# A hybrid layer on eight cores: the first stretch in another order, and the head mask on ScalarE

## The chip, the cores and the metric

One Trainium2 chip, eight NeuronCores on two dies (cores 0 to 3 and 4 to 7). All eight run the same program, on data of their own. Within a core, TensorE, VectorE, ScalarE, GpSimd and SyncE each work off their own list of instructions in order and meet at semaphores; 16 DMA engines move data for all of them. The metric is the device time of the slowest core in microseconds (us).

## The reference

Input is `hidden` of shape (2, 1024, 128). The kernel computes, per sequence, three blocks one after the other: a gated recurrent block (a), a mixture block with attention and four experts (f), a block with Fourier sums (b), and the mixture once more for the rows that a core returns. The change touches the first block only. Cut to what matters:

```python
x = layernorm(hidden)                       # 128 channels, 16 heads of 8
ctrl = x @ W_ctrl + b_ctrl                  # update, angle, candidate, q, k, v, alpha, beta, gate
q, k, v = (silu(causal_conv4(t)) for t in (q_in, k_in, v_in))
q, k = q / norm_per_head(q), k / norm_per_head(k)
alpha, beta = sigmoid(a_in), sigmoid(be_in)
for t in range(1024):                       # per head, S is 8 x 8
    delta = v[t] - S.T @ k[t]
    S = alpha[t] * S + beta[t] * outer(k[t], delta)
    read[t] = S.T @ q[t]
    vec = u[t] * rotate(vec @ W_block) + (1 - u[t]) * c[t]
out = (concat(rmsnorm(read), rmsnorm(vec)) @ W_out + b_out) * sigmoid(gate_in)
```

## The kernel before

Four cores share a sequence of 1024 tokens: each computes it whole in the first blocks and only its own 256 rows in the last. Block a cuts the sequence into 8 segments of 128 tokens and each segment into 8 chunks of 16 tokens (C = 16, 64 chunks in all). Partitions hold (segment, head) lanes for the chunk work.

The first stretch prepares all chunks at once. TensorE transposes the normed rows, projects them and convolves q, k and v as four shifted products with weights already multiplied by the taps (`CWT`, L1412 on GpSimd, from `CBC`, the taps in every partition). VectorE forms products of keys with later keys of the same chunk, in three groups of pairs (`pair_products`, L538 to L549, on `PAIR0` to `PAIR2`); TensorE sums them per head (`head_sums`, L651). GpSimd forms the same products of queries with keys in the same buffers afterwards. The decays within a chunk (`GAM`, a chain of 16 short products at L1435) are scaled by the rate `QF` = beta / |k|^2 (L1443). VectorE multiplies key sums with decays (`LA`, L1144), forms `ZK` (L1152) and solves the keys by 15 dependent pairs of products and subtractions (L1158, L1159), and decays the query sums into `PA`. `W0` (L1448), `VX` (L1454) and `QD` (L1460) are GpSimd's scalings of keys, values and queries. TensorE turns `WX`, `VX`, `KX` by transposes (`turned`, L684), ScalarE copies them (`WT`, `VT`, `KT`).

The recurrence then runs over 63 chunk steps on VectorE (`step`, L1223 and L1226). For each segment, ScalarE masks the keys by chunk (`keys_by_chunk`, L979), TensorE makes two 128 x 512 maps (L772), and VectorE masks them by head (`maps_masked`, L1189), sums them (L1195, L1196) and spreads them (L1202); TensorE sums per head (`steps_of_segment`, L779). The work for segment g + 1 stands between the steps of segment g. Between the steps stand also the inputs of a tree over the vector part (`tree_input`) and, from step 36, the pieces of the reads (`read_piece`). GpSimd meanwhile solves the rates of the reads (`solve_rates`, L1357, L1358, started when all of `PA` is there) and then runs the tree (`fold`, `unfold`).

The order on each engine is written out by hand. SyncE issues all the loads of the start; TensorE, ScalarE, VectorE and GpSimd wait for the seven loads of `a_loaded`, the last of which is the output bias `about`. Semaphores `a_full` and `a_read` count the PSUM banks written and read in the order of TensorE's products; names like R_KEYS are such counts.

## Time and profile before

| | us |
|---|---|
| median of 3 runs | 472.29 (472.23 to 487.45) |
| profiled execution, its own time | 469.6 |
| its span (slowest core, 4) | 467.8 |
| spans of the eight cores | 461.4 to 467.8 |

| engine | busy us | share of the span |
|---|---|---|
| TensorE, products | 336.8 | 72% |
| VectorE | 319.2 | 68% |
| ScalarE | 254.1 | 54% |
| GpSimd | 214.3 | 46% |

No engine is busy throughout: the stages have different limits. Block a ends at about 202 us. In its first 91 us the chain goes through loads, TensorE, ScalarE, GpSimd and then VectorE; from 91 to 170 us it is VectorE's steps with what stands between them. In the profile, SPq and ACTq are the queues of SyncE and ScalarE, L12 is line 12 of the kernel, and PE, DVE, ACT and POOL are TensorE, VectorE, ScalarE and GpSimd.

### The profile page before, as it was taken

The numbers are of one execution on the slowest core, as the hardware profiler recorded it, in microseconds if no ns is written. First come the engines' busy times: TensorE is split into PE (matmuls) and PEld (weight loads), VectorE is DVE, ScalarE is ACT, GpSimd is POOL, SyncE is SP. The second block draws the span as 40 slices with busy tenths as digits, with TensorE's granted clock in tenths as the row PEclk, the third lists the DMA queues.
The fourth block names the chain that finished last, engine by engine and source line by source line (L and its number), as shares of the span: only waits on it lengthen the run. The fifth ranks groups of instructions, "written<-read, shape, count | busy, mean of one in ns | idle before, by whom it ended". The sixth has DMA issues, their size and how long they took to land.

```text
span 467.8 us, 6864 instructions; the slowest of 8 cores (461.4 to 467.8 us)
## 1 busy us (share of the span) xinstructions
PE 336.8 (72%) x2398; PEld 196.0 (42%) x2398; DVE 319.2 (68%) x751; ACT 254.1 (54%) x488; POOL 214.3 (46%) x287
## 2 busy tenths in 40 slices
PE   0499956535575759863788999799997685738676
PEld 0244543213353549842121222256755472624455
DVE  3487798699979977888389744557237977503644
ACT  1147653703474454455799899765444316338551
POOL 7417969699699697031494444400000220225400
PEclk9999985866685555796599999999999798559969
DMA  7311112540533358105860000000000001651000
GB/s 184 81 29 49 27 34 45 110 150 0 147 80 90 97 142 209 50 1 181 250 200 2 1 1 1 1 0 1 0 0 2 0 1 34 186 136 41 1 2 11
DMA packets 27484, 30.19 MB, mean 65 GB/s; under 512 B 3466, under 2 KB 23610, under 8 KB 27322
## 3 DMA queue, kind: packets, MB, share of 16 engines
q1 hardware_dynamic: 25578, 22.94, 18.7%
q10 hardware_dynamic: 1872, 6.82, 5.6%
q8 instruction: 19, 0.31, 0.3%
q14 instruction: 15, 0.12, 0.1%
HBM read 19.74 MB, written 7.38 MB: 58 GB/s over the span
## 4 chain that ended last, share of the span: by engine, by line
DVE 35%; PE 29%; ACT 16%; issue 7%; DMA 6%; POOL 3%; SPq 2%; ACTq 0%; POOLq 0%; DVEq 0%
ACT PX L2259 7%; PE PS L2104 5%; PE PS L2097 4%; DVE DEN L2423 3%; PE PS L2123 3%; PE PS L2085 3%; DMA about<-a_bout 3%; DVE PS L1159 2%; DVE PRD L1158 2%; DVE VW L1223 2%; DVE VW L1226 2%; PE PS L677 2%; PE PS L2057 2%; POOL GAM L1435 2%; DMA RB<-rates_d 2%
## 5 line engine op out<-in xcount | busy, mean ns | idle before, releaser
L2259 ACT ACTIVATE PX<-PS 128x1024 f32<-128x1024 f32 (+3 forms) x112 | 85.5, 955 | 15.6 <-PE PS L2057 12.9
L1980 POOL TENSOR_TENSOR PX<-PX,maskf 128x256 f32<-128x256 f32 (+1 forms) x48 | 44.0, 942 | 33.9 <-ACT PX L2259 33.9
L2085 PE MATMUL PS<-PX,VA 128*32 128x512 f32 (+9 forms) x640 | 54.3, 435 | 4.7 <-POOL PX L1980 4.2
L2057 PE MATMUL PS<-QS,KS 64*128 64x512 bf16 (+9 forms) x320 | 37.7, 308 | 15.7 <-DMA QS<-qs_d 8.2
L779 PE MATMUL PS<-PRD,same_head 128*128 128x512 f32 x16 | 14.7, 1016 | 32.2 <-DVE PRD L1202 32.2
L2057 PEld LDWEIGHTS PS<-QS,KS 64*128 64x128 bf16 x320 | 12.1, 96 | 56.9 <-ACT PX L2259 33.5
L2423 DVE RECIPROCAL DEN<-DEN 128x512 f32<-128x512 f32 (+1 forms) x12 | 33.8, 2820 | 0.4
L1742 POOL TENSOR_TENSOR TKV<-QKF,VF 128x260 f32<-128x260 f32 x1 | 1.2, 1205 | 65.9 <-DVE QKF L1685 65.9
L998 ACT ACTIVATE LQK<-PRD 32x256 f32<-32x256 f32 x32 | 13.3, 415 | 33.1 <-DVE PRD L1210 32.9
L2422 DVE LOAD_MASK_SELECT DEN<-PS x12 | 0.2, 14 | 44.6 <-PE PS L2085 44.2
L1980 POOL TENSOR_TENSOR PX<-PX,mask_own 128x128 f32<-128x128 f32 x32 | 14.5, 469 | 23.5 <-ACT PX L2259 22.8
L2097 PE MATMUL PS<-HT,fw 128*128 128x512 f32 (+1 forms) x54 | 23.4, 579 | 2.2 <-ACT HT L507 1.8
L2085 PEld LDWEIGHTS PS<-PX,VA 128*32 128x32 f32 x640 | 14.5, 112 | 22.5 <-POOL PX L1980 11.7
L677 PE MATMUL PS<-HT,CWT 128*128 128x512 f32 (+3 forms) x48 | 23.4, 644 | 0.0
L794 PEld LDWEIGHTS PS<-QW,LQK 128*128 128x128 f32 x128 | 22.4, 263 | 0.0
L794 PE MATMUL PS<-QW,LQK 128*128 128x32 f32 x128 | 21.9, 325 | 0.0
L2475 DVE SCALAR_TENSOR_TENSOR X<-PS,wts,X 128x96 f32<-128x96 f32 x32 | 9.5, 316 | 17.9 <-PE PS L2123 17.3
L1972 POOL TENSOR_TENSOR VA<-QKV,rrms 128x256 f32<-128x256 f32 x8 | 5.0, 654 | 34.1 <-DVE rrms L2360 34.1
L547 POOL TENSOR_TENSOR PAIR<-CY 128x1024 f32<-128x1024 f32 (+15 forms) x16 | 20.5, 1318 | 0.0
L779 PEld LDWEIGHTS PS<-PRD,same_head 128*128 128x128 f32 x16 | 3.6, 280 | 34.2 <-DVE PRD L1202 34.2
L1357 POOL TENSOR_TENSOR XL<-PA,LA 128x120 f32<-128x120 f32 (+7 forms) x15 | 15.0, 1003 | 4.9 <-issue 3.8
L988 ACT ACTIVATE VW<-VW,head_in_four 128x64 f32<-128x64 f32 x32 | 8.5, 338 | 15.6 <-DVE VW L1226 15.6
(357 smaller groups left out, 911.1 us busy)
## 6 DMA issues: line engine op xcount, KB each, us to landing
RB<-rates_d ACTq DMA_DIRECT2D x13, 512.0 KB, 4.7
KS<-ks_d SPq DMA_DIRECT2D x16, 128.0 KB, 3.0
QS<-qs_d SPq DMA_DIRECT2D x16, 128.0 KB, 3.1
KS<-ks_d SPq DMA_DIRECT2D x8, 256.0 KB, 4.1
RB<-rates_d SPq DMA_DIRECT2D x3, 512.0 KB, 7.7
ks_d<-QP SPq DMA_DIRECT2D x4, 384.0 KB, 2.6
LQK<-CY SPq DMA_DIRECT2D x16, 64.0 KB, 2.6
rates_d<-PA SPq DMA_DIRECT2D x1, 1024.0 KB, 4.5
```

The costliest lines, as they stand in the source:

```text
L547: last = eng.tensor_tensor(to[:, :, first[s]:first[s] + C - later], side[:, :, later:C], bcast(keys[:, :, s], 2, C - later), ALU.mult)
L677: last = pe.matmul(PS[:, k, skip:CH], CWT[:, 4 * n + j, :], HT[:, t + skip - back_by:t + CH - back_by], start=(j == 3), stop=True, skip_gr ...
L779: pe.matmul(PS[:, STEP_BANK[g % 2], :], same_head[:], LANE_MAPS.rearrange("p i c -> p (i c)"), start=True, stop=True).then_inc(steps_full, 1)
L794: last = pe.matmul(to, SB[:, 1 - g % 2, HALF * u + i], QW[:, :, tokens(g * NC + HALF * u + i)], start=False, stop=True, skip_group_check=True)
L1357: link(eng.tensor_tensor(pv, bcast(PA[:, :, r:C, r], 3, r), bcast(LA[:, :, r, 0:r], 2, n), ALU.mult))
L1980: pool.tensor_tensor(block, block, bcast(L.mask[:], 1, 2 * halves), ALU.mult).then_inc(L.probs_masked, 1)
L2057: last = pe.matmul(PS[:, 2 * (u % DEPTH) + side, at:at + w - c0], KS[g][rows, pair, kt * P:(kt + 1) * P], QS[g][rows, pair, qc * w + c0:(q ...
L2085: last = pe.matmul(PS[32 * h:32 * h + 32, SCORES_BANKS + it % 2, c0:w], VA[g][:, kt, h, :], px[:, i % 2, at:at + w - c0], start=(kt == 0), ...
L2097: last = pe.matmul(PS[:, bank + m, 0:w], fw[:, col + m * P:col + (m + 1) * P], HT[:, c * CH:c * CH + w], start=True, stop=True)
L2104: last = pe.matmul(PS[:, bank + m, 0:w], fmid[:, first + k, m * P:(m + 1) * P], h, start=(k == 0), stop=(k == len(parts) - 1))
L2259: act.activation(tile(PX[u % PDEPTH][:]), tile(PS[:, k:k + 2, :]), ACT.Exp).then_inc(L.probs_ready, 1)
L2423: link(v.reciprocal(DEN[:, 0:w], DEN[:, 0:w]))
```

## The change

Loads: SyncE's list becomes X in two halves with a semaphore each, then the small constants and the alpha and beta weights; the output weights and the two broadcast biases follow under a semaphore of their own, `a_late`. ScalarE issues the taps (as one row), the unit matrix and the projection weights. The taps reach all partitions through three matmuls with a row of ones, and VectorE instead of GpSimd multiplies them into the weights. Centering runs in two halves.

TensorE's order becomes: angles, alpha and beta, key convolution, two update projections, squares, first key sums, two candidate projections, query convolution, the two later key sums, value convolution. GpSimd forms all query products ahead of `VX`; the fill of `PA` moves to its start. On VectorE, `w_consts` and the scaling of the output weights go behind the key products, the scaling of `fw` goes to ScalarE; the third group of own decays goes behind the maps of segment 0. The key masks of segment 0 are made from PSUM ahead of the copies. The head mask of segments 1 to 7 is four ScalarE operations, `masked_maps`.

```diff
-            for dst, src in ((aw, a_w), (awab, a_wab), (asm, a_small), (awout, a_wout)):
+                sp.dma_start(X[:, t, :], x.rearrange("(t p) d -> p t d", p=P)[:, t, :]).then_inc(x_loaded[c], 16)
+            for dst, src in ((asm, a_small), (awab, a_wab)):
                 sp.dma_start(dst[:], src).then_inc(a_loaded, 16)
-            sp.dma_start(CBC[:].rearrange("p n d -> p (n d)"), a_conv.partition_broadcast(P)).then_inc(a_loaded, 16)
-            sp.dma_start(abog[:], a_bog.partition_broadcast(P)).then_inc(a_loaded, 16)
-            sp.dma_start(about[:], a_bout.partition_broadcast(P)).then_inc(a_loaded, 16)
+            sp.dma_start(awout[:], a_wout).then_inc(a_late, 16)
+            sp.dma_start(abog[:], a_bog.partition_broadcast(P)).then_inc(a_late, 16)
+            sp.dma_start(about[:], a_bout.partition_broadcast(P)).then_inc(a_late, 16)
...
+            pe.wait_ge(ones_set, 1)
+            pe.wait_ge(eye_loaded, 32)
+            for n in TAP_ORDER:
+                pe.matmul(PS[:, TAP_BANK + n, :], ones[0:1, :], tap_row[:, 4 * n * D:4 * (n + 1) * D],
+                          start=True, stop=True).then_inc(rows_spread, 1)
...
+            pe.wait_ge(a_loaded, FIRST_LOADED)
...
+                        last = pe.matmul(PS[g * H:(g + 2) * H, AB_BANK, w * ST:(w + 1) * ST], awab[:, 2 * w + e, :],
                                          HT[:, t:t + ST], start=(e == 0), stop=(e == 1))
             last.then_inc(a_full, 1)
-            for col, _ in PAIRS[3:]:
+            convolved(0, 0)
+            convolved(0, 1)
+            pe.wait_ge(cwt_ready, 3)
+            for col, _ in PAIRS[1:3]:
                 pair(col)
             pe.wait_ge(ones_set, 3)
...
-                pair_group_summed(i, False)
-            convolved(2)
-
-            pe.wait_ge(wx_ready, 1)
-            pe.wait_ge(rate_ready, 1)
+            pair_group_summed(0, False)
+            pe.wait_ge(a_read, R_AB)
+            for col, _ in PAIRS[3:]:
+                pair(col)
+            pe.wait_ge(a_read, R_UPDATES)
+            convolved(1, 0)
+            convolved(1, 1)
+            pair_group_summed(1, False)
+            pair_group_summed(2, False)
+            convolved(2, 0)
+            convolved(2, 1)
+
```

```diff
             pair_group_summed(0, True)
+            pe.wait_ge(tokens_ready, 2)
+            pair_group_summed(1, True)
             banks.all_read()
-            pe.wait_ge(pool_scaled, 2)
+            pe.wait_ge(pool_scaled, POOL_VX)
...
             pe.wait_ge(kx_ready, 2)
             pe.wait_ge(pa_copied, PAIR_GROUPS[1][-1] + 1)
             turned(KX, 1, KEY_TURN[1])
-
-            pe.wait_ge(tokens_ready, 2)
-            pair_group_summed(2, True)
 
...
+            pe.wait_ge(kt_ready, 3)
             maps_of_segment(0)
+            pe.wait_ge(tokens_ready, 2)
+            pair_group_summed(2, True)
             maps_of_segment(1)
...
+            act.dma_start(tap_row, a_conv.unsqueeze(0)).then_inc(eye_loaded, 16)
+            act.dma_start(ident[:], eye).then_inc(eye_loaded, 16)
+            act.dma_start(aw[:], a_w).then_inc(a_loaded, 16)
+            for g in range(NCH):
+                act_sqrt(act, ask, stat[:, g * TPC:(g + 1) * TPC])
...
+                first = PS[:, KEY_TURN[u], :].rearrange("p (d l) -> p d l", l=P)[:, :, 0:H]
+                for i in range(HALF):
+                    last = act.activation(KM[:, 0, u, i].rearrange("p (h d) -> p d h", d=HD)[:, 0:HD // 2], first,
+                                          ACT.Copy, scale=in_quarter[:, i:i + 1])
+                if u:
+                    last.then_inc(keys_masked, 1)
                 act.activation(lanes_of(KT, u)[:, 0:HD // 2],
                                PS[:, KEY_TURN[u], :].rearrange("p (d l) -> p d l", l=P), ACT.Copy).then_inc(tokens_ready, 1)
 
             pair(ANG[:], 4, ACT.Identity, ANG_BANK)
-            act.wait_ge(taps_ready, 3)
+            reads.next()
+            link(act.activation(ALP[:], PS[:, AB_BANK, 0:ST], ACT.Sigmoid, bias=bias(S_BAB)))
+            act.activation(BET[:], PS[:, AB_BANK, ST:2 * ST], ACT.Sigmoid, bias=bias(S_BAB + 1)).then_inc(a_read, 1)
+            act.wait_ge(taps_ready, 2)
             convolved(0)
 
-            act.wait_ge(taps_ready, 5)
+            act.wait_ge(cwt_ready, 3)
             act.wait_ge(a_read, R_KEYS)
...
+            act.wait_ge(keys_stage, KEYS_TRIG)
+            act.activation(SIN[:], SIN[:], ACT.Sin)
+            act.activation(COS[:], COS[:], ACT.Sin)
+            act.wait_ge(pool_scaled, POOL_GAM)
+            act.activation(NG0[:].rearrange("p (c s) -> p c s", s=C), GAM[:, :, 0:C, 0], ACT.Copy,
+                           scale=-1.0).then_inc(lanes_scaled, 1)
+            act.wait_ge(lanes_clear, 3)
+            for d in range(HD):
+                last = act.activation(KX[:, d, :, C + d], GAM[:, :, C, 0], ACT.Copy)
+            last.then_inc(lanes_scaled, 1)
             convolved(1)
             act.wait_ge(a_read, R_QUERIES)
...
+            act.wait_ge(pool_scaled, POOL_W0)
+            act.activation(WX[:, :, :, 0:C], W0[:].rearrange("p d (c s) -> p d c s", s=C), ACT.Copy
+                           ).then_inc(lanes_scaled, 1)
+            act.wait_ge(w_loaded, W_LOADED)
+            act.activation(fw[:, 0:3 * D], fw[:, 0:3 * D], ACT.Copy, scale=fn[:, 0:1])
+            act.activation(fw[:, 3 * D:], fw[:, 3 * D:], ACT.Copy, scale=fn[:, 1:2]).then_inc(fw_ready, 1)
             convolved(2)
```

```diff
+            def masked_maps(g):
+
+                act.wait_ge(maps_ready, g)
+                act.wait_ge(maps_full, g + 1)
+                src = PS[:, MAP_BANK[g % 2], :].rearrange("p (n h x) -> p n h x", n=2 * NC, x=HD)
+                for h in range(ROWS // HD):
+                    last = act.activation(MASKED[:, :, h], src[:, :, h], ACT.Copy, scale=head_in_four[:, h:h + 1])
+                last.then_inc(maps_masked, 1)
...
-            keys_by_chunk(0)
             keys_by_chunk(1)
             keys_by_chunk(2)
+            masked_maps(1)
...
+                if c == MASKS_AT and g + 2 < SEG:
+                    masked_maps(g + 2)
...
-            v.wait_ge(a_loaded, 112)
-            link(v.tensor_scalar(nwb[:], asm[:, S_WB:S_WB + 4], -1.0, None, ALU.mult))
-            for i in range(3):
-                v.tensor_scalar(awout[:, i], awout[:, i], asm[:, S_RMS + i:S_RMS + i + 1], None,
-                                ALU.mult).then_inc(wout_ready, 1)
-            w_scale(v, link)
-            v.wait_ge(fw_ready, 3)
+            for c in range(NCH):
+                tc = slice(c * TPC, (c + 1) * TPC)
+                v.wait_ge(x_loaded[c], 16)
+                dve_stats(v, link, X, mv, range(c * TPC, (c + 1) * TPC))
+                v.tensor_scalar(stat[:, tc], mv[:, tc, 1], LN_EPS, None, ALU.add).then_inc(to_act, 1)
+            for c in range(NCH):
+                tc = slice(c * TPC, (c + 1) * TPC)
+                ans.wait()
+                link(v.reciprocal(rstd[:, tc], stat[:, tc]))
+                for i in range(tc.start, tc.stop):
+                    last = center_and_scale(v, XL, i, rstd)
+                last.then_inc(a_normed, 1)
+
+            v.wait_ge(a_loaded, FIRST_LOADED)
+            for i, n in enumerate(TAP_ORDER):
+                col = (A_Q, A_K, A_V)[n]
+                v.wait_ge(rows_spread, i + 1)
+                v.tensor_tensor(CWT[:, 4 * n:4 * n + 4], PS[:, TAP_BANK + n, :].rearrange("p (j d) -> p j d", d=D),
+                                bcast(aw[:, col:col + D], 1, 4), ALU.mult).then_inc(cwt_ready, 1)
+            w_heads(v, link)
...
-            for i in range(2):
-                pair_products(v, i, False, kk_prod)
+            pair_products(v, 0, False, kk_prod)
 
             v.wait_ge(pair_full, 1)
             v.tensor_scalar(SS[:], PS[:, SS_BANK, 0:ST], L2_EPS, None, ALU.add).then_inc(to_act, 1)
-            v.wait_ge(to_act, 2)
+            v.wait_ge(to_act, NCH + 1)
             link(v.reciprocal(QF[:], SS[:]))
             v.wait_ge(a_read, R_AB)
-            v.tensor_tensor(QF[:], QF[:], BET[:], ALU.mult).then_inc(rate_ready, 1)
+            v.tensor_tensor(QF[:], QF[:], BET[:], ALU.mult).then_inc(keys_stage, 1)
+            pair_products(v, 1, False, kk_prod)
             pair_products(v, 2, False, kk_prod)
+            w_consts(v, link)
+            v.wait_ge(a_late, LATE_LOADED)
+            for i in range(3):
+                v.tensor_scalar(awout[:, i], awout[:, i], asm[:, S_RMS + i:S_RMS + i + 1], None,
+                                ALU.mult).then_inc(wout_ready, 1)
...
+                first = PS[:, KEY_TURN[u] + 1, :].rearrange("p (d l) -> p d l", l=P)[:, :, 0:H]
+                v.tensor_tensor(KM[:, 0, u].rearrange("p i (h d) -> p i d h", d=HD)[:, :, HD // 2:HD],
+                                bcast(first, 1, HALF), bcast(bcast(in_quarter[:], 2, HD // 2), 3, H),
+                                ALU.mult).then_inc(kt_ready, 1)
                 v.tensor_copy(lanes_of(KT, u)[:, HD // 2:HD],
                               PS[:, KEY_TURN[u] + 1, :].rearrange("p (d l) -> p d l", l=P)).then_inc(kt_ready, 1)
 
-            v.wait_ge(pair_full, SSQ_FULL + 3)
-            decayed_pairs(2, True, PA, pa_copied)
-            v.wait_ge(pool_scaled, 2)
+            v.wait_ge(pool_scaled, POOL_VX)
...
+            first_masked()
             maps_summed(0)
             maps_spread(0)
+            v.wait_ge(pair_full, SSQ_FULL + 3)
+            decayed_pairs(2, True, PA, pa_copied)
             for n in range(READS_FROM + PIECES):
                 g, c = divmod(n, NC)
                 if n < CHUNKS - 1:
                     step(n)
                 if g + 1 < SEG:
-                    if c == 0:
-                        maps_masked(g + 1)
                     if c == 1:
                         maps_summed(g + 1)
```

```diff
+            link.open(pool.memset(PA[:], 0.0))
...
             pool.tensor_copy(back[:, 0], ident[:].rearrange("p (c r) -> p c r", r=ROWS)[:, :, 0:C]).then_inc(lanes_clear, 1)
             for d in range(HD):
                 pool.memset(WX[:, d, :, C + d], 1.0)
 
-            pool.wait_ge(a_loaded, 112)
-            def tap_weights(n):
-                col = (A_Q, A_K, A_V)[n]
-                pool.tensor_tensor(CWT[:, 4 * n:4 * n + 4], CBC[:, 4 * n:4 * n + 4], bcast(aw[:, col:col + D], 1, 4),
-                                   ALU.mult).then_inc(taps_ready, 1)
-
-            tap_weights(TAP_ORDER[0])
+            pool.wait_ge(a_loaded, FIRST_LOADED)
             taps = asm[:, S_CONV:S_CONV + 12].rearrange("p (n j) -> p n j", j=4)
             link(pool.tensor_tensor(tapb[:], taps, bcast(asm[:, S_BQKV:S_BQKV + 3], 2, 4), ALU.mult))
             pool.tensor_copy(cb[:, :, 0], tapb[:, :, 3]).then_inc(taps_ready, 1)
-            pool.wait_ge(taps_ready, 2)
+            pool.wait_ge(taps_ready, 1)
...
                 else:
                     ins.then_inc(taps_ready, 1)
-            for n in TAP_ORDER[1:]:
-                tap_weights(n)
-            pool.wait_ge(ones_set, 3)
-            pool.memset(PA[:], 0.0).then_inc(ones_set, 1)
 
             pool.wait_ge(a_read, R_AB)
             link(pool.memset(GAM[:].rearrange("p c t s -> p c (t s)")[:, :, ::C + 2], 1.0))
...
             pool.wait_ge(lanes_loaded[1], 16 * SEG)
-            pool.wait_ge(ng_ready, 1)
+            pool.wait_ge(lanes_scaled, LANES_NG)
             pool.tensor_tensor(W0[:], LQK[:, 1], bcast(NG0[:], 1, HD), ALU.mult).then_inc(pool_scaled, 1)
             pool.wait_ge(a_read, R_QUERIES)
             pool.wait_ge(pair_full, 2)
             pair_products(pool, 0, True, qk_prod)
-            pool.wait_ge(root_k, 1)
+            for i in range(1, len(PAIR_GROUPS)):
+                pool.wait_ge(pair_full, 2 + i)
+                pair_products(pool, i, True, qk_prod)
+            pool.wait_ge(lanes_scaled, LANES_RK)
             pool.wait_ge(lanes_loaded[2], 16 * SEG)
             pool.tensor_tensor(VX[:, :, :, 0:C], VD[:].rearrange("p d (c s) -> p d c s", s=C),
                                bcast(RK[:].rearrange("p (c s) -> p c s", s=C), 1, HD), ALU.mult).then_inc(pool_scaled, 1)
-            for i in range(1, len(PAIR_GROUPS)):
-                pool.wait_ge(pair_full, 2 + i)
-                pair_products(pool, i, True, qk_prod)
             pool.wait_ge(lanes_loaded[0], 16 * SEG)
             pool.tensor_tensor(QD, QD, bcast(GAM[:, :, 1:, 0], 3, HD), ALU.mult).then_inc(pool_scaled, 1)
-            pool.wait_ge(k_solved, 1)
```

Beyond this, semaphores of one value each are merged into counters (`pool_scaled`, `lanes_scaled`, `keys_stage`), and `w_scale` is split into `w_heads` (unit matrix only, early) and `w_consts`.

## Rows read from the trace of the kernel before

**Rows 1.** Chain of waits, first stretch: start us, us, what (xcount).
```profile
5.17 12.61 DMA about<-a_bout
...
20.50 1.97 PE PS L647 x4
22.47 9.10 PE PS L677 x16
...
45.77 4.22 POOL GAM L1443
50.02 2.66 DVE LA L1144 x15
52.68 3.40 DVE PS L1152
```

**Rows 2.** Order of time, 20 to 28 us: start us, us, engine line operation.
```profile
20.66 1.82 DVE L1498 TENSOR_SCALAR fw<-fw,fn 128x1156 f32<-128x1156 f32 x1
...
21.83 1.78 POOL L1412 TENSOR_TENSOR CWT<-CBC,aw 128x512 f32<-128x512 f32 x1
...
22.40 1.23 DVE L1500 TENSOR_TENSOR fqk<-fqk 128x8 f32<-128x8 f32 x1
...
25.71 1.80 POOL L1429 MEMSET PA<- 128x2048 f32 x1 [2.11 <-DVE pick L1110]
...
26.25 1.54 DVE L1117 TENSOR_SCALAR SIN<-ANG 128x512 f32<-128x512 f32 x1
```

**Rows 3.** Groups by form, 30 to 84 us: busy us, mean ns, idle before.
```profile
L1152 DVE TENSOR_TENSOR PS<-LQK,GAM 128x1024 f32<-128x1024 f32 x1 | 3.5, 3486 | 0.0
...
L547 POOL TENSOR_TENSOR PAIR<-CY 128x960 f32<-128x960 f32 x1 | 3.6, 3560 | 0.0
```

**Rows 4.** Order of time, centering, products of VectorE and of GpSimd.
```profile
9.99 2.14 DVE L479 TENSOR_SCALAR XL<-X,mv,rstd 128x128 f32<-128x128 f32 x8
...
32.31 6.18 DVE L547 TENSOR_TENSOR PAIR<-CY 128x960 f32<-128x960 f32 x7 [0.96 <-ACT CY L905]
...
40.02 3.91 DVE L547 TENSOR_TENSOR PAIR<-CY 128x512 f32<-128x512 f32 x8
...
49.94 2.38 POOL L1448 TENSOR_TENSOR VW<-LQK,NG 128x1024 f32<-128x1024 f32 x1
...
52.27 7.30 POOL L547 TENSOR_TENSOR PAIR<-CY 128x1024 f32<-128x1024 f32 x3
...
66.07 13.20 POOL L547 TENSOR_TENSOR PAIR<-CY 128x832 f32<-128x832 f32 x13
```

**Rows 5.** Order of time, from the value copies to the first step.
```profile
62.03 1.42 PE L657 MATMUL PS<-PAIR,pick 128*32 128x360 f32 x16
...
71.45 2.06 ACT L911 ACTIVATE VT<-PS 128x1024 f32<-128x1024 f32 x1 [2.06 <-PE PS L684]
...
72.16 2.68 PE L657 MATMUL PS<-PAIR,pick 128*32 128x368 f32 x16 [0.75 <-POOL PAIR L547]
...
78.74 1.09 ACT L967 ACTIVATE KX<-PS 128x512 f32<-128x512 f32 x2 [5.23 <-DVE PS L1159]
...
84.37 6.51 ACT L979 ACTIVATE KM<-KT,in_quarter 128x256 f32<-128x256 f32 x16
...
91.18 0.23 DVE L1223 TENSOR_TENSOR VW<-PS,VW 128x64 f32<-128x64 f32 x1 [1.22 <-PE PS L779]
```

**Rows 6.** The head mask's line, and what its engine waited for before it.
```profile
L1189 DVE TENSOR_TENSOR VW<-PS,head_in_four x8: 680/681/692, 87.4 to 153.3; 128x512 f32<-128x512 f32 x8
...
  PE PS L772: 1.1, 2
```

**Rows 7.** Order of time, GpSimd's tree and squares, TensorE's use of them.
```profile
123.12 3.95 POOL L1369 TENSOR_TENSOR TRA<-TRA 128x1536 f32<-128x1536 f32 x1 [4.05 <-issue]
...
177.75 1.89 POOL L1479 TENSOR_TENSOR XL<-TRV 128x1024 f32<-128x1024 f32 x1
...
182.97 3.60 PE L857 MATMUL PS<-ones,XL 64*128 64x1 f32 x32
```

154 lines of the change are left out of this document (66 added, 88 removed).

## Prediction, made before the changed kernel ran

> **What bounds the kernel now.** I read the chain that ended last first, since it names what each microsecond of the first stretch waited for. TensorE does nothing until the last of ten loads, the output bias, lands at 17.8 us; the first projection runs from 20.50, the key convolution from 22.47, GpSimd's scaling of the decays (GAM) from 45.77, the decayed key sums (LA) from 50.02, the first product of the key solve (ZK) to 56.08 [rows 1]. The solve on VectorE then takes to 78.7, where ScalarE starts on its result, and the first step of the recurrence starts at 91.18 [rows 5].
>
> The second view is the order of time of VectorE and GpSimd side by side, because the change puts work of both at the same moment. VectorE's scaling of fw ends at 22.48, GpSimd's tap product, started at 21.83, ends at 23.61, and VectorE's product of eight elements, started at 22.40, takes 1.23 us and ends just behind it, at 23.63. The range reduction (1.54 us) ends just behind a fill of 1.80 us that ran since 25.71 [rows 2]. ZK took 3.49 us: it started at 52.58, beside GpSimd's first query product (52.27 to 54.3), and ended at 56.07, so 1.8 us are its own; GpSimd's next product, 960 columns, then took 3.56 us where 1.8 us belong to it [rows 3]. So here the two engines take turns, instruction by instruction. The LA products, which read one operand from PSUM, ran beside GpSimd's W0 product without loss (2.66 us for 15) [rows 1, 4].
>
> The Trainium skill (SBUF — State Buffer, Who interferes with whom) says that a VectorE instruction with two SBUF inputs contends with a GpSimd instruction that reads SBUF, and that the one that comes second fully blocks. By that rule the time would come out as in my forecast, about 474 us; without it, as in rival A, 460 us.
>
> **The change, part by part.** All times are of the profiled execution (span 467.8 us, 469.6 us by its own time); the median of the runs is 472.3 us, 2.7 us more, and I add the sum to that.
>
> Loads and centering. No one waits for the three late constants any more. The centering ended at 12.1 us before [rows 4]; now the statistics start with the first half of X, some 2.5 us sooner, but GpSimd's fills (PA now among them) run to about 11 us, and each may hold a centering operation for 1.8 us as in [rows 2]. Bounds for the last centering: 9.5 and 13.5 us; I take 12.4, nearer the clash that the rows show. The last transpose and copy add 1.6 us: first projection at 14.0 instead of 20.50. The broadcast of the taps by three matmuls and the three VectorE products from PSUM fall ahead of this and beside it: nothing, and 2 us if VectorE gets there late. ScalarE issues three loads ahead of its first table load; it is done with both by 4 us and first asked at 5.5: nothing. SyncE's list only gets shorter; its later DMAs keep their order.
>
> The Trainium skill (DMA: Bandwidth & Descriptors, Issuing engines are not separate DMA queues) says that loads issued from two engines interleave on the same 16 DMA engines. By that, the second half of X would come about 2 us later because the weights on ScalarE's queue share with it, an estimate that makes the sum 2 us larger at most, 476.
>
> Keys. From the first projection to the start of VectorE's key products were 11.8 us (20.50 to 32.31) [rows 1, 4]; the alpha and beta products now lie between, mostly in place of slow ones: 0.5 us, between 0 and 2. Keys read at 26.3. The first product group (3.1 us, half of the 6.18 for seven) and sum and reciprocal (38.5 to 40.02, 1.5 us) [rows 4]: rate (QF) at 30.9. GpSimd's GAM products start sooner too and are done by then.
>
> Products. Before, the later two groups ended at 43.9, while GpSimd ran only short operations, and GAM was scaled after them. Now the rate releases GpSimd's scaling (4.2 us) at the same moment as VectorE's second group; then W0 (2.4 us). TensorE gets to the query convolution after the first key sums (29.4 and 0.9 us) and two projections (2.0), and takes 7 to 9 us as for the keys [rows 1]: read at 39 to 41. Its products follow on GpSimd: the first group is 5.5 us (7.30 less ZK's 1.8), the second 6.2 us of the 13.20. The third needs the last key sums. VectorE's own twelve products are 5.9 us (3.1 and 2.8 of the 3.91) [rows 1, 4]. Taking turns, the sum 4.2 + 2.4 + 5.5 + 6.2 + 5.9 = 24.2 us passes before VectorE is through: 55.1. No turns at all would give 36.8 for VectorE. I take the turns, since [rows 2, 3] show them at each place where both have such work.
>
> Then the constants and the output weights, moved behind the products: eight short operations, 2.0 us (bounds 1.5 and 6, if they take turns as well). LA 2.7 us: 59.8. ZK 1.8 us and half a turn: 62.1, which is **6.0 us later** than 56.08.
>
> Values. GpSimd scales them after all query products. TensorE's last key sums wait for 55.1, and the value convolution is queued behind them: 2.1 + up to 9.1 us [rows 1] to 66.3; reading them, the DMAs into lanes and the scaling (7.3 us from read to scaling before) end at 77. TensorE then has weight turns, gates and own sums: 9.1 us (54.4 to 63.45) and 2.7 for the next group, to 78.1; two turns of the values with ScalarE's copies are 7.4 us (66.1 to 73.5) [rows 5]. The last copy ends at 85.5, the keys are solved at 84.7 (62.1 + 22.6): **0.8 us** more; between 0 and 9, see rival B.
>
> First maps. The key masks of segment 0 come straight from PSUM, four quarter-size copies on ScalarE and one product on VectorE, instead of a copy (1.1 us) and four masks (16 in 6.51 us, 1.7 for four) behind it [rows 5]: about 1 us for 2.9, **1.9 us less**. The third group of own decays moves into VectorE's wait for the first step.
>
> Head mask. Eight masks cost VectorE 0.68 us each and 0.04 for the wait [rows 6]; seven go to ScalarE as four operations each. The new waits there (maps written, then spread) hold up what is queued behind, the states by head and the stages, only if the maps come after the segment's end. At most 5.0 us. Twice the mask waited for TensorE's maps [rows 6]; there ScalarE's four take longer than the one, so I count five: **3.6 us less**; bounds 0 and 5.0.
>
> GpSimd after this. Its solve of the rates starts after the moved decays, beside the first step instead of 4.5 us ahead of it, and so covers all of VectorE's tree inputs: **0.7 us** more (three two-input operations, 0.3 to 0.6 us each, half of it off the path). Its tree loses the idle 4.05 us, and its squares (from 177.75, 1.89 us) were 3.3 us ahead of TensorE's use at 182.97 [rows 7]: that margin is used up and no more. RB's loads keep their distance within 2 us.
>
> Sum: 6.0 + 0.8 - 1.9 - 3.6 + 0.7 = +2.0 us. 469.6 becomes 471.6; in the median 472.3 becomes **474.3 us**. Its own range goes from 466 (start and masks at their best) to 482 (constants in turns).
>
> **Rivals.** A, the turns do not bite: the query products come late enough, or VectorE goes first. VectorE is free at 38.8, TensorE's sums (behind the query convolution, done at about 40.4) at 43, LA ends at 44.5 and not at 52.68: 8.2 us less, and -1.9 - 3.6 + 0.7 + 0.3 make -12.7, 459.6 us; 457 with the centering at 9.5. For it: the start is certain to come forward and the key work is short. Against: [rows 2, 3]. Between A and the forecast, only the scaling and W0 take turns: LA starts at 45.4 (38.8 + 6.6), ZK ends 5.7 us sooner, the values cost 1.2: sum -9.3, 463 us.
>
> B, slower: TensorE becomes the bound. It idles for some 12 us for VectorE's products with the value convolution behind them, and may go on slowly: the sixteen convolution products took 9.10 us after its first idle stretch [rows 1]. If these 9.1 us and the 11.8 us behind them grow by some 45% (an estimate), the values arrive at 94 where the keys are solved at 84.7: 9 us instead of 0.8, 482.5 us. It decides as soon as the values are turned later than 84.7. Against it: before, this work ran at the pace that I take.
>
> C, the mask does not shorten the recurrence, as ScalarE and TensorE pace it: 3.6 us more, 478; this lies within the forecast's range.
>
> **Numbers.** Forecast with C 0.52, A 0.25, the case between 0.11, B 0.12. Range for eight in ten: 457 (A at its best) to 481. Two per cent of 472.3 is 9.4 us, about what a measurement can tell: faster means under 462.9, slower over 481.7. Faster: A and a third of the case between, 0.28. Slower: most of B and a little of the constants in turns, 0.12. Same: 0.60.
>
> **What would show it.** Right: first projection at 13 to 15 us; VectorE's key products stretched past 50 us with one GpSimd product between any two; LA from 56 to 58; first step 4 to 6 us later than 91.2 and the recurrence 3 to 4 us shorter; GpSimd's tree without a gap ahead of it. Wrong: key products over by 40 and LA near 42 (A), a first projection at 17 or later, ScalarE's copy of the values ending well after the key solve (B), or segments of the recurrence as long as before (C).

## The result

The changed kernel takes **481.67 us** (median of four runs, 479.43 to 500.34), the kernel before, run beside it, 472.26 us. The ratio is 1.0187 (95% interval 1.0138 to 1.0236): 1.9% slower. The forecast was 474.3 us, range 457 to 481. Single runs in which one die was slowed are left out of every ratio here, though not of the medians and ranges. The profiled execution has a span of 477.6 us, again on core 4 (the cores: 471.0 to 477.6), 467.8 before.

The first look is at the cores, because the forecast was made on one of them. This is the first projection on core 1 of the kernel before, and then of the changed kernel (start us, us, engine, line, operation, idle before it).

```profile
17.09 1.97 PE L647 MATMUL PS<-HT,aw 128*64 128x512 f32 x4 [0.69 <-ACT HT L507]
```

```profile
14.49 1.97 PE L657 MATMUL PS<-HT,aw 128*64 128x512 f32 x4 [0.69 <-ACT HT L508]
```

Core 4 had been at 20.50 [rows 1], the latest of the eight; their median is 17.81. After, core 4 starts at 15.70 and the median core at 14.48. So what follows is compared by **medians over the eight cores**, each core's time taken from its own order of time. The last column is the forecast's shift, which was worked out on core 4. The last state of the recurrence is turned by a transpose on VectorE; "used" is the end of TensorE's products with the squares.

| us | before | after | shift | forecast |
|---|---|---|---|---|
| first projection | 17.81 | 14.48 | -3.3 | -6.5 |
| VectorE's key products begin | 29.19 | 26.73 | -2.5 | -6.0 |
| they end | 40.72 | 54.14 | +13.4 | +11.2 |
| ZK ends | 53.11 | 60.55 | +7.4 | +6.0 |
| ScalarE copies the solved keys (KX) | 75.79 | 85.34 | +9.6 | +6.8 |
| first step | 88.09 | 95.46 | +7.4 | +4.9 |
| GpSimd's solve starts | 83.26 | 95.50 | +12.2 | about +9 |
| last state turned | 169.08 | 174.09 | +5.0 | +2.0 |
| GpSimd's squares end | 176.07 | 188.31 | +12.2 | |
| TensorE has used the squares | 183.53 | 192.04 | +8.5 | +2.0 |
| first projection of block f | 197.97 | 206.59 | +8.6 | +2.0 |
| the same in the second mixture | 382.56 | 391.90 | +9.3 | +2.0 |

**The turns.** The changed kernel in order of time, core 4: GpSimd's scaling of GAM and its W0, the two engines' products side by side, VectorE's first LA and ZK.

```profile
32.34 4.86 POOL L1492 TENSOR_TENSOR GAM<-GAM,QF 128x2048 f32<-128x2048 f32 x1 [3.48 <-DVE QF L1183]
...
37.16 3.00 POOL L1497 TENSOR_TENSOR VW<-LQK,NG 128x1024 f32<-128x1024 f32 x1
...
46.21 8.67 POOL L555 TENSOR_TENSOR PAIR<-CY 128x896 f32<-128x896 f32 x5
...
46.61 8.39 DVE L555 TENSOR_TENSOR PAIR<-CY 128x320 f32<-128x320 f32 x5
...
56.59 2.65 DVE L1197 TENSOR_TENSOR LA<-PS,GAM 128x120 f32<-128x120 f32 x15
...
59.15 2.27 DVE L1206 TENSOR_TENSOR PS<-LQK,GAM 128x1024 f32<-128x1024 f32 x1
```

From 46.6 to 55 us each engine makes five products in the same stretch: one for one. VectorE's later twelve are over at 55.00, where the forecast has 55.1; before, eight of them took 3.9 us [rows 4].

**TensorE and the values.** The same view around the values; the third number in brackets is what the engine stood idle for.

```profile
55.06 2.15 PE L667 MATMUL PS<-PAIR,pick 128*32 128x288 f32 x16 [12.15 <-DVE PAIR L555]
...
57.14 8.69 PE L686 MATMUL PS<-HT,CWT 128*128 128x512 f32 x16
...
71.04 2.36 POOL L1506 TENSOR_TENSOR VX<-VW,RK 128x1024 f32<-128x1024 f32 x1 [4.93 <-DMA VW<-CY]
...
76.00 5.00 PE L667 MATMUL PS<-PAIR,pick 128*32 128x360 f32 x32
...
80.94 1.09 PE L693 MATMUL PS<-ident,VX 128*128 128x128 f32 x8
...
86.09 2.01 ACT L928 ACTIVATE VT<-PS 128x1024 f32<-128x1024 f32 x1 [2.02 <-PE PS L693]
...
87.89 1.12 ACT L994 ACTIVATE KX<-PS 128x512 f32<-128x512 f32 x2
```

VX was ready at 73.4 and TensorE came to it at 80.94; the values' last copy ends at 88.1, when the keys have been solved for 4 us. In the windows of TensorE (us, busy us, granted clock, DMA share, GB/s) the last key sums, behind the idle 12 us, and the query sums just ahead of the turns went at the lower level, 1.2 GHz:

```profile
55.00:57.20 2.20, 2.14 (x17) 0.50 0.00 0
76.00:81.00 5.00, 5.00 (x34) 0.52 0.00 0
```

The other cores differ here. On core 3 TensorE had the same work in the same order behind the same idle stretch (12.16 us), but the sums ahead of the turns went at the upper level, 2.4 GHz (the last row is the window):

```profile
72.13 2.65 PE L667 MATMUL PS<-PAIR,pick 128*32 128x360 f32 x32
74.71 1.09 PE L693 MATMUL PS<-ident,VX 128*128 128x128 f32 x8
72.00:76.00 4.00, 3.81 (x42) 1.00 0.00 0
```

There the keys are copied 0.03 us after they are solved. Over the cores this delay is 0.03 us twice, 0.7 twice and 3.9 four times, so the 2.2 us in the medians lies between cores that lose little and cores that lose 3.9. Why some cores were granted the upper level and others not stays open.

**GpSimd's chain.** The end of block a in the changed kernel: two requests, the read that waits for the second one's data, the squares, and TensorE behind them.

```profile
162.94 0.52 ACTq L637 DMA_DIRECT2D RB<-rates_d  x1
163.43 0.52 SPq L631 DMA_DIRECT2D VI<-VE  x1
...
167.81 0.19 POOL L1436 COPY TRV<-VI 128x2 f32<-128x2 f32 x1 [4.40 <-DMA VI<-VE]
...
188.46 1.89 POOL L1528 TENSOR_TENSOR XL<-TRV 128x1024 f32<-128x1024 f32 x1
...
190.50 3.58 PE L870 MATMUL PS<-ones,XL 64*128 64x1 f32 x32 [3.32 <-POOL XL L1528]
```

TensorE now waits 3.32 us for GpSimd, where it waited for nothing before [rows 7]. The tree begins without a gap, as forecast (131.15 on this core), yet 8.0 us later than in [rows 7]. The read waits that long on seven of the eight cores; on core 3 the load came 6.7 us ahead of the small request, and it landed after 1.7 us.

### The profile page after: what moved, and what is told of

Read it like the earlier page. It is cut to its first block, busy times and chain, and to the rows that moved or that the text cites. A ratio compares the mean times of both kernels' runs of the same rounds, so it can differ in the third digit from the quotient of the medians.

```text
span 477.6 us, 6914 instructions; the slowest of 8 cores (471.0 to 477.6 us)
## 1 busy us (share of the span) xinstructions
PE 352.1 (74%) x2404; PEld 204.0 (43%) x2404; DVE 332.2 (70%) x749; ACT 264.6 (55%) x524; POOL 213.0 (45%) x284
## 4 chain that ended last, share of the span: by engine, by line
PE 35%; DVE 21%; POOL 18%; ACT 12%; issue 8%; DMA 4%; SPq 2%; POOLq 0%; ACTq 0%; DVEq 0%
ACT PX L2308 7%; DVE PAIR L555 5%; PE PS L2153 5%; PE PS L2146 4%; POOL PA L1416 4%; PE PS L686 3%; DVE DEN L2472 3%; POOL XL L1415 3%; PE PS L2172 3%; PE PS L2134 3%; POOL TRA L1427 2%; POOL TRT L1428 2%; POOL TRA L1429 2%; PE PS L2106 2%; PE PS L2046 2%
## 5 line engine op out<-in xcount | busy, mean ns | idle before, releaser
L2308 ACT ACTIVATE PX<-PS 128x1024 f32<-128x1024 f32 (+3 forms) x112 | 85.5, 949 | 16.0 <-PE PS L2106 13.4
L555 DVE TENSOR_TENSOR PAIR<-CY 128x960 f32<-128x960 f32 (+14 forms) x15 | 26.2, 1816 | 4.7 <-ACT CY L922 4.7
L806 PEld LDWEIGHTS PS<-QW,LQK 128*128 128x128 f32 x128 | 24.2, 281 | 0.0
L555 POOL TENSOR_TENSOR PAIR<-CY 128x1024 f32<-128x1024 f32 (+15 forms) x16 | 21.8, 1403 | 4.1 <-PE PS L667 2.4
L806 PE MATMUL PS<-QW,LQK 128*128 128x32 f32 x128 | 23.4, 339 | 0.0
L667 PE MATMUL PS<-PAIR,pick 128*32 128x336 f32 (+3 forms) x96 | 11.2, 611 | 14.2 <-DVE PAIR L555 14.2
```

Source lines behind the costliest of these rows:

```text
L555: last = eng.tensor_tensor(to[:, :, first[s]:first[s] + C - later], side[:, :, later:C], bcast(keys[:, :, s], 2, C - later), ALU.mult)
L806: last = pe.matmul(to, SB[:, 1 - g % 2, HALF * u + i], QW[:, :, tokens(g * NC + HALF * u + i)], start=False, stop=True, skip_group_check=True)
L2308: act.activation(tile(PX[u % PDEPTH][:]), tile(PS[:, k:k + 2, :]), ACT.Exp).then_inc(L.probs_ready, 1)
```

## The experiments

Theory after the result: (1) beside GpSimd's query products VectorE's key products take turns with them; (2) with the value convolution queued behind these products, TensorE brings the values later than the keys; (3) the end of block a is the later of two chains, the recurrence and GpSimd's, and GpSimd's has become the later one. Each had a rival, as told with the runs.

**The query products held back.**

```diff
-            pool.wait_ge(pair_full, 2)
+            pool.wait_ge(pair_full, 4)
             pair_products(pool, 0, True, qk_prod)
```

> The changed kernel with one edit: GpSimd starts its query products only once TensorE has summed the last group of key products. The theory of turns: beside these query products VectorE's key products took 1816 ns each and ended at 55.06 us; without them they go at the 0.7 us of the kernel before (10.1 us for 15) except beside GAM's scaling and W0, so they end at 43 to 45, the first copy of LA starts near 46 instead of 56.6, the first step falls to 86 to 90 instead of 97.5, if the values do not take over (VX then waits for query products that begin 10 us later, and the first step stays near 94). Time 468 to 476. The rival, that VectorE's products are long by themselves in their new place (their tiles, TensorE beside them): they still end at 53 to 55, the query products only come later, and the time rises to 484 to 490.

Measured: 472.64 us, 1.0015 times the kernel before (0.9987 to 1.0042), so all of the loss is gone. Order of time, core 3:

```profile
30.94 12.36 DVE L555 TENSOR_TENSOR PAIR<-CY 128x768 f32<-128x768 f32 x12
...
44.71 20.41 POOL L555 TENSOR_TENSOR PAIR<-CY 128x1024 f32<-128x1024 f32 x16 [5.78 <-PE PS L667]
46.73 2.66 DVE L1197 TENSOR_TENSOR LA<-PS,GAM 128x120 f32<-128x120 f32 x15
```

The products end at 43.5 (median) instead of 54.14. Holding back one engine's work, none of it removed, brings the first step 9.2 us forward (95.46 to 86.28). The values still bind: the keys are solved at 74.00 and copied at 75.52, 1.5 us later. The rival falls: it asked for a slower kernel. But 86.28 is also 1.8 us ahead of the kernel before, and the last state is turned 4.1 us ahead of it (164.98 and 169.08), and still the time is no better. That is what the third theory says: GpSimd's squares, 3.7 us later than before (179.79 and 176.07), now set the end.

**The mask alone, in the kernel before.** `masked_maps` and its place from the diff; VectorE waits on a semaphore that nothing else waits on.

> The kernel before with one edit: the head mask of segments 1 to 7 on ScalarE, read from PSUM with a scale per head, as in the changed kernel. If the mask was worth what its seven products took on VectorE, the recurrence from the first step to the last state transpose shrinks from 80.94 to 77 to 79 us, as it did in the changed kernel (78.75), and the time falls by 2 to 4 us, 468.5 to 470.5, since here GpSimd's solve is not late. If GpSimd's chain or TensorE's use of the squares binds this end too, the time stays within 1 us of the kernel before.

Measured: 469.98 us, ratio 0.9963 (0.9929 to 0.9997), some 1.7 us, at the low end of what was expected; the interval reaches down to 0.1 us. From the first step to the last state turned it is 78.2 us instead of 81.0, 2.8 us less, and TensorE has used the squares 3.0 us sooner (180.53 and 183.53). By the trace, the mask on ScalarE is worth it by itself.

**The fills behind the centering.**

```diff
-            link.open(pool.memset(PA[:], 0.0))
...
+            pool.wait_ge(a_normed, NCH)
+            link.open(pool.memset(PA[:], 0.0))
             for t in (KX, WX, VX):
                 pool.memset(t[:], 0.0).then_inc(lanes_clear, 1)
```

> The changed kernel with one edit: GpSimd fills PA, KX, WX and VX only after the centring of the input. One VectorE instruction of 128x4 elements lasted from 5.38 to 10.66 us there, beside three of these fills. If it waited for the fills, it takes under 0.5 us now, the centring ends at 9 to 10.5 instead of 13.84, the first projection comes at 12 to 13 instead of 15.7, and all up to the first step moves by about 3 to 4 us: 477 to 479. If it waited for its data (the second half of the input, or the tap rows), the centring still ends at 13 to 14 and the time stays at 481 to 482.

Measured: 480.27 us, ratio 1.0167 (1.0126 to 1.0207). The order of time of VectorE and GpSimd in the changed kernel, core 4, shows the instruction in question and the fills beside it; below it the same instruction with the fills away, core 6.

```profile
5.38 5.28 DVE L1139 TENSOR_SCALAR stat<-mv 128x4 f32<-128x4 f32 x1
...
5.31 1.81 POOL L1459 MEMSET KX<- 128x2048 f32 x1
7.05 1.81 POOL L1459 MEMSET WX<- 128x2048 f32 x1
8.80 1.81 POOL L1459 MEMSET VX<- 128x2048 f32 x1
```

```profile
6.38 0.17 DVE L1139 TENSOR_SCALAR stat<-mv 128x4 f32<-128x4 f32 x1
```

It did wait for the fills. But 5.28 us was core 4's alone: on the other seven its longest was 0.21 to 1.79 us, and the median core's first projection comes 1.3 us sooner (13.18 and 14.48), not 3 to 4. The size was again taken from one core. The time's interval overlaps that of the changed kernel, so only the earlier start is shown.

**The mask back on VectorE, in the changed kernel.**

> The changed kernel with one edit: the head mask of segments 1 to 7 back on VectorE at the first step of the segment before. If the gain of the recurrence (2.2 us) was given back because GpSimd's chain ends later than the states, this changes the time by less than 1 us: 481 to 483. If the mask's gain reaches the end, the time rises by 2 to 4 us: 484 to 486.

Measured: 483.08 us (482.26 to 483.25), between the two expectations, in too few runs for a ratio. Medians: first step 1.8 us later, last state 4.9, TensorE through with the squares only 1.4.

The edit acts behind the first step and can't have moved it. The kernel with the later loads, last below and also unchanged up to there, has it at 97.29, again 1.8 us late. So at this place the medians of one profile carry a scatter of some 2 us, and an edit that acts behind the first step is better read from that step on. Counted so, the last state comes 3.1 us later (81.8 us behind the first step, and 78.6), and the use of the squares not later at all (96.2 and 96.6): in the changed kernel the mask's gain was hidden completely. One reason is that GpSimd is not as late here. The slower recurrence asks for its load 5.3 us ahead of the small transfer, and this lands in 1.7 us again (core 5):

```profile
158.53 0.52 ACTq L637 DMA_DIRECT2D RB<-rates_d  x1
163.84 0.52 SPq L631 DMA_DIRECT2D VI<-VE  x1
165.57 0.19 POOL L1423 COPY TRV<-VI 128x2 f32<-128x2 f32 x1 [1.76 <-DMA VI<-VE]
```

**The third group of query sums back ahead of the maps.**

```diff
+            v.wait_ge(pair_full, SSQ_FULL + 3)
+            decayed_pairs(2, True, PA, pa_copied)
             v.wait_ge(pool_scaled, POOL_VX)
...
             turned(KX, 1, KEY_TURN[1])
+            pair_group_summed(2, True)
```

(and taken away behind the first maps)

> The changed kernel with one part undone: the sums and decays of the third group of query products stand ahead of the first maps again, as in the kernel before, so GpSimd may start its solve sooner. Medians over the 8 cores: in the changed kernel the solve starts 0.04 us after the first step (95.50 and 95.46), in the kernel before 4.8 us ahead of it (83.26 and 88.09), and its squares end 4.2 us and more before TensorE has read them. If GpSimd's chain sets the end of the first block, the solve starts near 91, the squares end near 182 to 184 instead of 188.3 (3 of it because the small transfer between the two halves of the tree no longer stands behind a 512 KB load), and the time falls by 2 to 4 us, to 477 to 479.5. If the recurrence sets it, the decays only come ahead of the first step (1.3 us) and the time rises by 0 to 1.3 us.

Measured: 480.23 us, ratio 1.0195 (1.012 to 1.0269). Medians: the solve starts at 92.98 instead of 95.50, the squares end at 183.50 instead of 188.31, and TensorE is through with them at 189.84 instead of 192.04, though the first step comes 1.3 us later (96.74), which lies within the scatter named above. GpSimd did set the end; it is freed by 4.8 us, and only 2.2 of that reach the end, since the recurrence, 1.3 us later, then binds. Counted from the first step the use of the squares comes 3.5 us sooner (93.1 and 96.6).

**Held products and the third group early.** The first experiment, and the third group's sum and decays directly behind the second's, where VectorE was idle:

```diff
             pair_group_summed(1, True)
+            pair_group_summed(2, True)
             banks.all_read()
...
             decayed_pairs(1, True, PA, pa_copied)
+            v.wait_ge(pair_full, SSQ_FULL + 3)
+            decayed_pairs(2, True, PA, pa_copied)
             w_center(v)
```

> The kernel with the held query products, and the third group of query sums and decays directly behind the second, where VectorE stood idle for 1.4 to 3 us. In that kernel the last state was turned 4.1 us sooner than in the kernel before (164.98 against 169.08, medians of the cores) and TensorE had read the squares at the same time (183.52 against 183.53), since GpSimd's squares came 3.7 us later. If GpSimd held the gain back, its solve starts at 77 to 79 instead of 86.4, the squares end by 173, TensorE has read them by 179.5 to 180.5, and the time is 468 to 470. If something else holds it, the time stays at 472 to 473.

Measured: **466.44 us**, ratio 0.9886 (0.9829 to 0.9943). The solve starts at 77.06, the squares end at 171.75, TensorE is through at 177.93, 5.6 us ahead of the kernel before. The gain is larger than expected. The interval leaves out a ratio of 1, so the gain is real, though small.

**And the fills late as well.**

> The same kernel as the one before it in this job, and GpSimd's four large fills behind the centring too. In the changed kernel moving the fills took 1.3 us off the first projection (13.18 against 14.48, medians of the cores) and 1.4 us off the time. If that adds to the rest, 466.5 to 469, 1 to 1.5 us under the kernel with the third group early. If the keys' part is bound by another thing by then (the values' DMA, TensorE), there is no difference to it.

Measured: **465.12 us**, ratio 0.9858 (0.9801 to 0.9914); this is the kernel called the fastest below. Core medians put the first projection at 12.69, against 14.73 in the run before it, and TensorE's end at 176.35, another 1.6 us. Against the run before it the time differs by less than the two intervals are wide, so of this addition the trace is the evidence. Its solve, and the transfer for which GpSimd waited 4.40 us in the changed kernel, on core 5:

```profile
76.27 0.40 POOL L1414 TENSOR_TENSOR XL<-PA,LA 128x120 f32<-128x120 f32 x1 [1.16 <-issue]
...
148.00 0.18 POOL L1435 COPY TRV<-VI 128x2 f32<-128x2 f32 x1 [1.77 <-DMA VI<-VE]
```

**Values ahead of the second query sums.** `pair_group_summed(1, True)` back behind `turned(VX, 1, ...)`.

> The changed kernel with one part undone: TensorE turns the values ahead of the sums of the second query group, as in the kernel before. In the changed kernel the turns start at 78.5, 6.5 us after VX was ready, and the copy of the solved keys 2.2 us after they were solved (85.34 and 83.18, medians of the cores). If the late values cost these 2.2 us, the copy starts at 83.2 to 83.7, and the first step and GpSimd's solve behind it come 1.6 to 2.2 us sooner: time 479 to 480.5. If TensorE is late by its clock and what stands ahead of the sums, the turn gains under 1 us and the time stays within 0.7 us of the changed kernel's 481.7.

Measured: 482.41 us, ratio 1.0231 (1.0179 to 1.0284). The turns start 0.8 us sooner (77.75), the copy of the keys not at all (85.59 and 85.34); it comes 2.4 us after the keys are solved, as late as before. The order of these sums wasn't the cause. The first step comes 1.8 us later. The second turn of the keys waits for decays of just that group, now summed later, which would explain it; but two kernels with no edit ahead of the first step show the same 1.8 us, so it may be scatter.

**The value convolution ahead of the last key sums.**

```diff
             pair_group_summed(1, False)
-            pair_group_summed(2, False)
             convolved(2, 0)
             convolved(2, 1)
+            pair_group_summed(2, False)
```

> The changed kernel with one edit: TensorE makes the value convolution ahead of the sum of the last key products instead of behind it. TensorE stood idle for 12 us before those products, and the convolution then ran at 57 to 66 us. If the values were late because the convolution stood behind VectorE's late products, it now runs from about 41 us, the turns of VX start at 70 to 73 instead of 78.5 (medians of the cores), the copy of the solved keys at 83.2 instead of 85.34, and the first step and GpSimd's solve come 2 us sooner: 479 to 480.3. If not, the turns start at 77 or later and the time stays at 481 to 482.5.

Measured: 479.98 us, ratio 1.0166 (1.0067 to 1.0265). Order of time, core 2:

```profile
42.05 7.12 PE L686 MATMUL PS<-HT,CWT 128*128 128x512 f32 x16
...
73.67 1.34 PE L693 MATMUL PS<-ident,VX 128*128 128x128 f32 x8
...
83.40 1.08 ACT L994 ACTIVATE KX<-PS 128x512 f32<-128x512 f32 x2 [2.69 <-DVE PS L1213]
```

The convolution falls into TensorE's idle stretch. The turns start at 71.95 (median) instead of 78.53, and ScalarE copies the keys as soon as they are solved (83.07 and 83.04) instead of 2.2 us later; ScalarE now waits for VectorE, no longer for TensorE, on all eight cores. The three kernels that leave everything ahead of the first step as in the changed one (the changed one, the mask back, the loads later) start the turns at 78.5 to 80.2, so 71.95 is far outside the scatter. First step and squares come 1.9 and 1.8 us sooner, as does the end of the block (190.25); this size is no larger than the scatter, and the interval of the time is too wide to show it. What is shown is the delay of the copy, which is gone.

**The output weights on ScalarE**, in the fastest kernel: three scalings leave VectorE and stand on ScalarE just ahead of the copies of the values.

> The fastest kernel so far (held query products, third group early, fills late) with VectorE's scaling of the output weights between the key products and LA, 3 instructions and about 2.5 us, done by ScalarE behind the sums of squares. If VectorE's own chain sets the keys, LA starts 1.5 to 2.4 us sooner (46.03 there, median of the cores), the keys are solved at 71.6 to 72.5 and the first step comes up to 2 us sooner, the time 463 to 464.5. If the values bind (their copies end at 73.62 there, against keys solved at 74.03), nearly nothing of it reaches the first step and the time is 464.5 to 465.5.

Measured: 465.43 us, ratio 0.9848 (0.9756 to 0.9939): no difference that could be told. LA starts 1.9 us sooner (44.11), the keys are solved 1.75 sooner (72.28), and the copy starts at 74.10 as before (74.09), right with the values' last copy, which ends at 74.33. Here the values bind, and the keys have slack. The values' last copy had ended at 73.62 in the fastest kernel; whether the scalings ahead of it on ScalarE cost these 0.7 us isn't shown.

**The mask back on VectorE, in the fastest kernel.**

> The same fastest kernel with the head mask of segments 1 to 7 back on VectorE. In the changed kernel this cost 1.4 us at the end of the first block, though the last state was turned 4.9 us later (3.1 of it behind the first step), since GpSimd's squares hid the rest. Here the squares end 6 us ahead of TensorE's last use of them, so if the hidden gain is that of the recurrence, all of it is lost now: last state turned 2.8 to 3.2 us later behind the first step, TensorE done with the squares as much later, time 467.5 to 468.5. If the mask is worth less than the recurrence shows, the time stays under 467.

Measured: 474.06 us (467.61 to 489.07), ratio 0.9946 (0.9893 to 0.9999). Against the fastest kernel's 0.9858 that would be some 4 us, but the two intervals overlap, so the trace is the evidence. The first step is the same within 0.2 us; the last state is turned 3.7 us later (165.63 and 161.91), and TensorE is through with the squares 3.7 us later (180.08 and 176.35). Counted from the first step both are 3.5 us, where the changed kernel lost nothing by the same edit. With GpSimd out of the way all of the mask's gain arrives.

**Loads of the rates one piece later.**

```diff
-                if k % HALF == 2 and 3 <= k // HALF + 3 < HALVES_N:
+                if k % HALF == 3 and 3 <= k // HALF + 3 < HALVES_N:
```

> The changed kernel with each later load of the rates (512 KB, ScalarE's queue) asked for one piece later. There the small transfer VI<-VE was asked for 0.49 us behind such a load and landed after 4.3 us; in the kernel before it came 4.15 us behind one and landed after 1.7. If it waits for the bytes of that load, it is asked for ahead of the load now, lands in 1.7 us, GpSimd's squares end 2.6 us sooner (185.7 against 188.31, median of the cores), and since they set the end of the block the time falls by 2 to 2.6 us, 479 to 479.7. If its time is its own, or another load stands ahead, it stays at 4.3 us and the time at 481 to 482.5.

Measured: 484.58 us (480.53 to 489.81), ratio 1.0196 (1.0069 to 1.0323), which doesn't resolve the difference; its two lowest runs, 480.53 and 480.56, lie between the two expectations. Order of time on core 3, the requests and the read:

```profile
156.98 0.52 ACTq L637 DMA_DIRECT2D RB<-rates_d  x1
163.61 0.52 SPq L631 DMA_DIRECT2D VI<-VE  x1
164.71 0.52 ACTq L637 DMA_DIRECT2D RB<-rates_d  x1
...
165.35 0.18 POOL L1436 COPY TRV<-VI 128x2 f32<-128x2 f32 x1 [1.77 <-DMA VI<-VE]
```

The 0.5 KB land after 1.7 us when they are asked for ahead of the 512 KB, after 4.3 when 0.49 us behind. GpSimd reads them 2.1 us sooner (163.70 and 165.83) although its solve had started 0.8 us later, and the squares end 2.15 us sooner. TensorE is through 2.1 us sooner (189.97); by then the recurrence, whose last state was 1.4 later, and the squares arrive together (189.93 and 189.90 by the relation below).

**One relation in all runs.** TensorE's last use of the squares comes 14.45 us after the last state is turned or 3.73 us after the squares end, whichever is later (medians, us):

| kernel | last state | squares end | later of the two | measured |
|---|---|---|---|---|
| before | 169.08 | 176.07 | 183.53 (state) | 183.53 |
| changed | 174.09 | 188.31 | 192.04 (squares) | 192.04 |
| held products | 164.98 | 179.79 | 183.52 (squares) | 183.52 |
| mask alone | 166.08 | 174.11 | 180.53 (state) | 180.53 |
| mask back | 179.00 | 187.59 | 193.45 (state) | 193.45 |
| third group back | 175.40 | 183.50 | 189.85 (state) | 189.84 |
| value convolution early | 172.25 | 186.53 | 190.26 (squares) | 190.25 |
| fastest | 161.91 | 170.39 | 176.36 (state) | 176.35 |
| fastest, mask back | 165.63 | 173.02 | 180.08 (state) | 180.08 |

The two constants are read off the first two rows; the other seven kernels meet them within 0.01 us. They describe these kernels and needn't hold for another. The held kernel stands there in full: its recurrence is 4.1 us better than before and its squares 3.7 us worse than before, which comes to 0.0.

## Why the prediction was wrong

The turns, the largest single term, were found and sized. The start, the values, the mask and GpSimd's chain were not, and all four came out worse than forecast.

**Loads and centering, sized wrongly.** -6.5 us was forecast for the first projection, and the median core gained 3.3, core 4 itself 4.8. The fills' effect had been bounded well (12.4 against 12.62 for the last centering), and the 14.0 forecast is near the median 14.48; but the 20.50 at which the sum began was the latest of eight cores, and the output bias landed last on it as well (17.78, where it was 14.3 to 17.4 on the others). The changed kernel waits for fewer loads, so the cores now lie within 1.7 us at this point where they had been 3.5 apart. The rows of the kernel before held this, on the other cores; the forecast read one.

**Products, right in the mechanism.** The forecast's 24.2 us of turns, from 30.9, gave 55.1; measured 55.00 on that core and 54.14 in the median. That it fits to 0.1 us is partly luck: the rate was there at 32.26, 1.4 later, and the turns took 22.7 us. Without the query products beside them they end at 43.5. With the rule of the Trainium skill (SBUF — State Buffer, Who interferes with whom), that a VectorE instruction with two SBUF inputs contends with a GpSimd instruction that reads SBUF, the trace agrees: one product for one product from 46.6 to 55 us. Rival A is ruled out; its middle case, in which only the scaling and W0 take turns, forecast LA at 45.4 and is the held kernel up to that point (46.1), yet not in its time (463 forecast, 472.64 measured), for it had nothing of GpSimd's later chain either. On core 4 ZK ended 5.4 us later than before, against the forecast's 6.0, and itself took 2.27 us where the sum has 2.3. The +7.4 of the medians comes from the start: the median core had been 3.0 us ahead of core 4 at this point and was 0.9 ahead after.

**Values, the term that was mis-sized: 0.8 us forecast, 2.2 measured** (3.9 on core 4). Rival B named the mechanism, that TensorE with the convolution queued behind 12 us of idling becomes late, and its threshold, the keys solved at 84.7 (83.2 measured), was passed. It was held to be worth 9 us and given 0.12; at a quarter of its price it happened. On core 4 VX came 3.6 us sooner than forecast (73.4, not 77), but TensorE needed 15.1 us from the end of the convolution to the turns, where the forecast had 11.8, the sums at 1.2 GHz among them; on core 3, at 2.4 GHz, it was 10.2 us and nothing was lost. So the term hangs on the granted clock as well as on the order. That its figure, 482.5, lies near the measured time comes from the other terms. The early convolution took the wait away at either level, the order of the sums didn't.

**First maps, right:** from the copy of the keys to the first step 12.3 us before, 10.1 after, -2.2 for -1.9.

**Head mask, nearly right in the recurrence, and missed at the end.** -3.6 was forecast for the stretch from the first step to the last state, and +0.7 for GpSimd's solve beside VectorE's inputs of the tree. The mask measured 3.1 us there in the changed kernel, 2.8 by itself and 3.5 in the fastest kernel. With the mask back the changed kernel's stretch is 0.8 us longer than before (81.8 and 81.0), about the forecast's 0.7, though its cause wasn't taken apart. Together -2.4 for -2.9. What failed is that the mask was counted in full on a path that no longer set the end.

**GpSimd, the step that failed:** "that margin is used up and no more". The margin was 3.7 us (183.53 less 3.73 less 176.07; the forecast has 3.3). By the forecast's own numbers the squares would come 5.4 us later (the solve 9.4 later, beside the first step, less the idle 4.05), which is the margin and the +2.0 of the end: both chains arrived together, with nothing to spare, so every further delay of GpSimd's had to reach the end in full and every gain of the recurrence to stop counting. Neither was said, and neither was in the range. The squares came 12.2 us later: 7.4 with the first step, 4.8 because the solve lost its lead over that step when the third group's decays moved behind the first maps (with them back, 3.8 us of it return), -2.9 for the gap in the tree, where 4.05 was counted, +2.9 for the small transfer. 12.2 less 3.7 is the +8.5 at the end. And "RB's loads keep their distance within 2 us" was wrong: the faster recurrence asked for a load 0.49 us ahead of a transfer that had come 4.15 us behind one, [4.40 <-DMA VI<-VE] above. The same happened on seven cores of eight, and on all eight in the held kernel. The page on DMA of the Trainium skill (DMA: Bandwidth & Descriptors, Issuing engines are not separate DMA queues) says that requests of different engines run on the same 16 DMA engines and interleave; the trace agrees, a small request on SyncE's queue landed late when it came right behind a large one on ScalarE's (4.3 us, against 1.7 ahead of it).

**Behind block a** another 0.7 us is added up to the second mixture. Block f's first projections went at the lower level on core 4, where they had gone at the upper (windows of the kernel before, then of the changed one):

```profile
201.80:204.70 2.90, 2.87 (x10) 1.00 0.00 0
```

```profile
208.70:214.10 5.40, 5.31 (x9) 0.52 0.00 0
```

That costs 2.5 us on the core that it strikes: two cores of eight before, three after, four with the held products. Whether it explains the 0.7 us stays open.

The sum by medians: +7.4 (ZK) +2.2 (values) -2.2 (first maps) -2.4 (recurrence) +3.5 (GpSimd later than the recurrence) +0.1 +0.7 (behind the block) = +9.3, against +9.4 in the time. The forecast's +2.0 was short by 1.4 (ZK), 1.4 (values), -0.3 (first maps), 0.5 (recurrence), 3.5 (GpSimd) and 0.8 (the rest).

## What to carry to other kernels

Where two chains meet at the end, keep the arrival of each in the sum and take the later at every change of either; a gain on one of them is worth what the other leaves of it, and the mask, counted from the first step to the use of the squares, was worth 2.8 us in the kernel before, nothing in the changed one and 3.5 us in the fastest. Before two-input work of GpSimd is moved beside two-input work of VectorE that others wait for, hold it back by one semaphore count and compare: here that was 1.9%, and with the sums it feeds put into an idle place it made the kernel 1.1% faster than the one before. And read a late start on all cores before costing what an earlier one brings; where an edit is worth less than 2 us, read it from the last landmark that it can't have moved.
